# The product block ahead of the second score in a two-pass attention

## What was changed

In a step with a block, TensorE is given the block before the second score; steps without one keep their order. The turning of an output, which takes place once in a unit, stays behind the second score and so now comes after the block of that step.

```diff
@@ -1553,11 +1553,11 @@
                         turn(turned_after(p))
                 if step == LAST_TURN:
                     turn(UNITS - 1)
+                if weighed_at(step) is not None:
+                    weigh(*weighed_at(step))
                 score(step, 1)
                 if output_at(step) is not None:
                     turn_output(output_at(step))
-                if weighed_at(step) is not None:
-                    weigh(*weighed_at(step))
             for k in range((KT - LAG) // 2, KT // 2 + 1):
                 weigh(UNITS - 1, k)
             turn_output(UNITS - 1)
```

## The program it belongs to

```python
attn = softmax(einsum('bhqd,bhkd->bhqk', qh, kh) * scale, axis=-1)   # 16 heads, 1024 x 6404, D = 8
out = einsum('bhqk,bhkd->bhqd', attn, vh)
```

## Baseline

| | |
|---|---|
| median of 3 runs | 1656.43 us (1656.4 to 1659.78) |
| profiled execution | 1659.95 us, span 1658.2 us |
| TensorE busy | 1500.6 us, 90% |
| VectorE busy | 1271.3 us, 77% |
| ScalarE busy | 1049.6 us, 63% |
| granted clock, mean | 0.964 |

### Its profile

The page is one execution under the profiler, slowest core; times in us unless marked ns, Lnnn a source line. Parts: engine busy times, 40 slices in busy tenths (PEclk is TensorE's granted clock), DMA queues, the critical chain, the costliest instruction groups (busy, mean ns, idle before and its releaser), DMA issues. The chain is left out here.

```text
span 1658.2 us, 24969 instructions
## 1 busy us (share of the span) xinstructions
PE 1500.6 (90%) x9349; PEld 565.8 (34%) x9349; DVE 1271.3 (77%) x1743; ACT 1049.6 (63%) x1868; POOL 75.4 (5%) x134
## 2 busy tenths in 40 slices
PE   7999995998677899999999999999999999999866
PEld 3678685444444322222222222222222222222124
DVE  5665656446799899989899988988989989887035
ACT  2321120223666288888888888887888878878851
POOL 0000003001212200000000000000000000000000
PEclk9999998999999699999999999999999999999986
DMA  7624100011000000000000000000000000000000
GB/s 250 241 80 159 80 0 15 27 34 47 20 19 10 8 12 1 1 1 1 1 1 1 1 1 1 1 1 1 1 1 1 1 1 2 1 1 1 0 1 13
DMA packets 31711, 43.06 MB, mean 26 GB/s; under 512 B 4469, under 2 KB 27834, under 8 KB 30714
## 3 DMA queue, kind: packets, MB, share of 16 engines
q1 hardware_dynamic: 31610, 41.69, 7.5%
HBM read 41.16 MB, written 0.52 MB: 25 GB/s over the span
## 5 line engine op out<-in xcount | busy, mean ns | idle before, releaser
L1581 ACT ACTIVATE x_probs<-banks 128x512 f32<-128x512 f32 (+1 forms) x1632 | 847.4, 602 | 165.3 <-PE banks L1518 164.7
L1609 DVE TENSOR_REDUCE x_cmax<-banks 128x2 f32<-128x986 f32 x728 | 831.9, 1182 | 95.2 <-PE banks L1505 70.8
L1518 PE MATMUL banks<-x_qs,kT 64*128 64x512 bf16 (+1 forms) x1632 | 486.6, 384 | 42.1 <-ACT x_probs L1581 23.7
L1533 PE MATMUL banks<-x_probs,v_nat 128*9 128x512 f32 (+1 forms) x3264 | 439.8, 601 | 0.2 <-ACT x_probs L1581 0.2
L1505 PE MATMUL banks<-kT,x_qs 64*128 64x493 bf16 x1456 | 374.2, 376 | 1.3 <-DVE x_cmax L1609 1.3
L1518 PEld LDWEIGHTS banks<-x_qs,kT 64*128 64x128 bf16 (+1 forms) x1632 | 121.3, 93 | 587.2 <-ACT x_probs L1581 539.8
L1214 DVE TENSOR_REDUCE cmax<-banks 128x512 f32 (+2 forms) x208 | 130.6, 667 | 14.5 <-PE banks L1058 12.6
L496 ACT ACTIVATE a_pr<-a_ms,a_nmax 128x6404 f32<-128x6404 f32 x8 | 45.1, 5641 | 148.4 <-DVE a_nmax L393 148.4
L326 PE MATMUL banks<-a_pT,a_ctx 128*128 128x128 f32 (+1 forms) x816 | 109.7, 278 | 4.7 <-DVE a_pT L420 4.7
L420 DVE COPY a_pT<-banks 128x512 f32<-128x512 f32 (+1 forms) x104 | 69.0, 670 | 57.7 <-PE banks L305 57.7
L1505 PEld LDWEIGHTS banks<-kT,x_qs 64*128 64x128 bf16 x1456 | 80.5, 94 | 88.8 <-DVE x_cmax L1609 73.8
(11 more groups left out here) (235 smaller groups left out, 903.3 us busy)
## 6 DMA issues: line engine op xcount, KB each, us to landing
a_ms<-in_fside_1xSxS_dram SPq DMA_DIRECT2D x6, 3202.0 KB, 10.3
a_ms<-in_fside_1xSxS_dram SPq DMA_DIRECT2D x10, 512.0 KB, 5.3
a_chunk<-in_ctx_dram SPq DMA_DIRECT2D x12, 256.0 KB, 4.8
p_chunk<-in_ctx_dram SPq DMA_DIRECT2D x12, 256.0 KB, 2.8
a_ms<-in_fside_1xSxS_dram SPq DMA_DIRECT2D x1, 1154.0 KB, 7.4
m_w<-in_L_ffn_w_gate_dram SPq DMA_DIRECT2D x16, 64.0 KB, 1.8
m_w<-in_L_ffn_w_up_dram SPq DMA_DIRECT2D x16, 64.0 KB, 1.9
m_w<-in_L_ffn_w_down_dram SPq DMA_DIRECT2D x16, 64.0 KB, 1.9
```

The source lines that it names most:

```text
L1518: pe.matmul(ps[SCB + tile % SB][0:rows, :], kT[64 * i:64 * i + 64, pair_of(w), kt * P:kt * P + rows], qs[64 * i:64 * i + 64, w % 2, 0, :], ...
L1533: mm = pe.matmul(ps[ACC][c:c + VW, :], vn[0:rows, kt, 2 * pair_of(w) + i, :], probs[0:rows, (first + 2 * kk + i) % PB, :], start=(k == 0), ...
L1581: nc.scalar.activation(probs[0:rows, tile % PB, :], ps[SCB + tile % SB][0:rows, :], ACT.Exp).then_inc(probs_ready, 1)
L1609: nc.vector.tensor_reduce(cmax[:, v % 2, :, t, j], big[:, bank:bank + 2, 0:PN], AX_X, ALU.max).then_inc(slot_free, 1)
```

## A guess before measuring

A TensorE-ScalarE loop of 2.37 us per pair of steps was taken as the bound, growing by 0.23 to 2.60; 300 x 0.23 = 69 us, cut to 62, gave 1718 us, range 1688 to 1738.

## Measured

Change in run time: +3.4%.

The changed kernel takes 1714.93 us (median of 4 runs, 1710.84 to 1716.56), the kernel before 1658.11 us beside it (4 runs, 1656.4 to 1661.15). The ratio is 1.0337, with a 95% interval of 1.0311 to 1.0363. The profiled execution took 1716.56 us with a span of 1714.8 us. The mean granted clock is 0.964, as before, so the clock is no part of it.

What follows compares the result with a forecast made beforehand.

Steps and rivals of the forecast that it cites:

- The bound: Second attention: a TensorE-ScalarE loop of 0.42 + 0.65 + 0.32 + 0.98 = 2.37 us sets the pace, VectorE close at 2.34.
- The saved wait: TensorE's 0.38 us wait before the second score: the block fills it, but that score's exponential is held back until after the block.
- The new leg: From next block step's first score to block: score and two piece matmuls, 0.23 + 0.32 = 0.55 us; period 2.60, 0.23 more.
- The sum: Whole kernel: 300 pairs of steps x 0.23 = 69 us slower, cut to 62 since part of the second piece half may hide.
- The share of pairs in the regular rhythm: Of about 364 pairs of steps, some six in seven, about 310, run regularly; unit ends have their own waits.
- The other side: ScalarE far enough ahead that the late exponential holds nothing up: period 2.34 us, about 1647 us; faster was given 0.08.

## Review

### Why the prediction was right

The main cause of the 57 us: the change puts a piece's two matmuls into the loop between TensorE and ScalarE that sets the pace of the second attention. The one of them that uses the same array rows as the score ahead of it makes each pair of steps 2.58 us instead of 2.37. With everything as changed but the pieces moved behind the second score, the kernel took 1656.66 us; with only that one matmul moved ahead of the first score, 1656.36 us; the kernel before took 1658.46 and 1656.79 us beside these two.

- *The bound.* The prediction took the pace from a loop (block, score, exponential, score, block), not from the busiest engine, and the trace of before gives the loop 2.37 us. This held. TensorE was shown 95 to 96% busy, yet two orders of the same matmuls differ by 57 us. VectorE is close: it needs about 1.17 us for each piece, 2.34 for two.
- *The saved wait.* TensorE's 0.38 us wait ahead of the second score was to be filled by the block, and it was, but this was no gain. The second score's exponential then starts only after the block, and the first score of the next block step needs it for its bank. In the changed kernel TensorE's weight load for that first score waits 0.75 us for the exponential. Two legs of the loop only change names, from first score to second and back. With the second score kept late and the pieces out of the leg there was no loss (1656.66 us), so the late score doesn't cost by itself; with the old order but the pieces between second score and block the kernel took 1727.79 us, so the pieces cost without it.
- *The new leg.* It was forecast at 0.23 + 0.32 = 0.55 us, and measured 0.52 (score at 1103.69, block at 1104.21), so the pair came to 2.58 instead of 2.60. The part of the reasoning that the first piece half is free beside the score and only the second adds time was right: with only the half on rows 64 to 127 left between score and block the kernel took 1656.36 us, with only the half on rows 0 to 63, 1713.39 us. The Trainium skill's page "TensorE: Matmul & The Clock Gate" (Part 3, The mechanism and Measured speedup vs the span model) says that matmuls on different row groups of the array run at the same time, starting about 4 ns apart, while matmuls start and end in program order. With the first the trace agrees: with only the half on the other rows left there, score and half both start at 1113.50, and with only the half on the same rows left, it starts 0.23 us after the score. With the order of starts it doesn't, and the trace decides: in the kernel with the old order and the pieces between second score and block, the half that the program gives first, on the score's rows, starts 0.22 us after the one that it gives second. So the description of the kernel before, that TensorE takes its instructions in program order, is too strong for two matmuls on different rows. The argument doesn't need it there: in the timelines the block, whose matmuls use all 128 rows, starts behind both halves of the piece ahead of it.
- *The sum.* Forecast were 62 us, from 300 pairs x 0.23 = 69, cut by 7 because part of the second half might hide. That reason was wrong: the half hides next to nothing, as score to block takes 0.53 us with it alone in between (the kernel of 1713.39 us) and 0.31 with the other half alone (1656.36 us). The term was a little too large in its other two factors, with 287 pairs at 2.57 to 2.59 us and 0.21 us for each, which makes 60. The share of pairs in the regular rhythm, six in seven, was taken from no row; while pieces run, the trace of the changed kernel has these 287 and 13 at 2.37 us. That 62 lies nearer to the measured 57 than 69 does is in part luck. Of the 60 us some came back at other places, as with this turning of queries (once in a unit the next queries are transposed on TensorE), in ScalarE's timeline of the kernel before and then of the changed one:

```profile
1123.58 1.57 ACT L1581 ACTIVATE x_probs<-banks 128x512 f32<-128x512 f32 x3 [0.31 <-PE banks L1518]
1126.09 0.60 ACT L1581 ACTIVATE x_probs<-banks 128x512 f32<-128x512 f32 x1 [0.93 <-PE banks L1518]
1127.38 2.07 ACT L1581 ACTIVATE x_probs<-banks 128x512 f32<-128x512 f32 x4 [0.70 <-PE banks L1518]
```

```profile
1156.09 2.06 ACT L1581 ACTIVATE x_probs<-banks 128x512 f32<-128x512 f32 x4 [0.52 <-PE banks L1518]
1159.57 2.06 ACT L1581 ACTIVATE x_probs<-banks 128x512 f32<-128x512 f32 x4 [1.42 <-PE banks L1518]
```

  From these four exponentials to the next four it is 1127.38 - 1123.58 = 3.80 us before and 1159.57 - 1156.09 = 3.48 after. How the rest splits among the ends of the units wasn't worked out.
- *The other side.* A fall to VectorE's 2.34 us a pair, 1647 us, was given 8 in 100. It needed the late exponential to hold nothing up. The trace shows that it holds TensorE up: the next block step's first score starts only at its release, after 0.27 us without a matmul.

### What to carry to other kernels

When an engine waits on a partner within a loop, follow the loop once around for the new order, with the release of each buffer, before counting the filled wait as a gain: the wait may only move to another instruction of the same loop. Then look at what stands between the released instruction and the one that closes the loop; work that needs nothing from the partner belongs ahead of the released instruction or behind the closing one. With two matmuls on different halves of the array, ask which half the instruction ahead of them uses: one of them may be free and the other not (here 0.31 and 0.53 us from score to block).

### What the runs showed that was not expected

A two-bank slot that is half filled ahead of a block and completed behind it costs more than the whole piece between score and block: 1827.3 us and 2.95 us a pair, against 1714.93 and 2.58. By its timeline, and by no further run, the slot is held through the block's 0.98 us, and VectorE's reduction of it (1.18 us) then falls into a new loop. The same number of matmuls, split around the first score instead with the half on that score's rows ahead of it, takes 1656.36 us.

Two matmuls on different halves of the array can start in the reverse of their order in the program: with a piece right behind a score on rows 64 to 127, its half on rows 0 to 63, second in the program, starts with the score at 1103.28, and its first half at 1103.50. In that kernel 311 of the 728 pieces start so, about 0.2 us apart. The signal that the piece is complete, which the second half gives, still comes only after both (at 1103.90 here).
